# Chunk 0 of x normed tile by tile, and new order tables for one transformer layer

## The chip, the cores and the metric

The kernel runs on the eight cores of one Trainium2 chip. Each core has five engines that run their own lists of instructions and wait for one another on semaphores: TensorE (PE) for matrix products, VectorE (DVE), ScalarE (ACT), GpSimd (POOL) and SyncE (SP), which here only issues DMAs. The metric is the device time of the slowest core, in microseconds, median of the runs.

## The reference

One layer on x of shape (4, 1024, 256), all in float32: causal attention with 16 heads of 16 and low-rank projections, then a feed-forward block between two Hadamard rotations, each with a layernorm ahead of it and one behind it.

```python
def attention(x):                      # x is layernormed
    q = x @ W_DQ.T @ W_UQ.T            # (4, 1024, 256), 16 heads of 16
    c_kv = x @ W_DKV.T                 # (4, 1024, 64)
    k, v = c_kv @ W_UK.T, c_kv @ W_UV.T
    scores = where(causal, q @ k.T / 4, -inf)
    return softmax(scores) @ v @ W_O.T + b_O

def ffn(x):                            # x is layernormed
    x = fwht(x * SU_ug) / 64
    h = silu(x @ W_gate.T * scale_gate) * (x @ W_up.T * scale_up)
    return (fwht(h * SU_dp) / 64) @ W_down.T * scale_down

x = x + layernorm(attention(layernorm(x)))
x = x + layernorm(ffn(layernorm(x)))
```

## The kernel before

Two cores share a batch row. Each core has 512 queries of its own, in four groups of 128 (qt 0 to 3), and all 1024 keys of the row, in four chunks `a` of 256 (two tiles of 128 rows each). Nothing passes between cores.

For a chunk the steps are these. VectorE takes mean and variance of its two tiles (`ln1 sums`, lines 1102 to 1110), GpSimd takes the root (`ln1 root`, L882; for chunks 1 to 3 also minus the mean times the root, L952 and L957), and then the tiles are normed: chunk 0 on VectorE (`ln1 norm`, L1132), the others on ScalarE (`ln1 apply`, L1027). TensorE transposes the chunk (`xt`, L1298), and ScalarE copies it out as xT (L1014). TensorE also makes the product of the two q weights once (`wq`, L1278, from `probs`, where the weights lie first; copied out at L995), then ckv, q, k and v (L1308, L1320, L1336, L1347).

q and k are then split into three bfloat16 parts: `hi` (ScalarE, L1019), `mid` (VectorE, the rest, L1138), `cast` (ScalarE, L1022) and `low` (GpSimd, L963). SyncE copies the parts into q_stack and k_stack, rows interleaved so that one matmul forms all the partial products: six strips for each q chunk (64 KB each) and six for each k chunk (128 KB each), all at L857, three from the high part, two from the cast one and one from the low one for q, and 3, 2 and 1 for k.

The scores are formed twice. First `sa` (L1367, L1370, the mask at L1374) gives them with queries on the partitions, and VectorE reduces each piece to row maxima (L1146). sa(0) needs the strips of q 0 and k 0, sa(1) those of q 1 and k 1 as well, so 24 strips. The maxima become part of q_stack, and `st` (L1393) forms the scores again, transposed, ScalarE takes the exponential (L1059), and `pv` (L1410) multiplies with v. Behind that come W_O, the norms, the Hadamard matrix, gate and up, W_down and the stores. W_down itself is rotated ahead of time on GpSimd (`mix`, L936), TensorE (`wd`) and ScalarE (L1009).

The order of each engine's instructions is not written by hand. A class `Plan` (line 469) runs a list scheduler when the kernel is built: it has tables for how long a step takes (`took`), how long a transfer takes (`transfer`), how early a step is due (`WINDOWS`, `FOLD_FROM`, `MIX_FROM` and the like), how much later a more urgent step may start and still be preferred (`SLACK`), how many PSUM banks a kind may hold (`CAPS`), in what order the first loads are issued (`EARLY`), and how many dummy matmuls of zeros stand ahead of a step (`WARM_UP`, written at L1272 into the bank that the step itself overwrites). What comes out is a fixed list per engine; on the chip each engine runs its list in order and waits where something is missing. So a number in the tables changes nothing but the order, and `WARM_UP` the dummies.

The core of the choice, and the dummies:

```python
first = min(start for start, _ in can)
_, start, _, op = min((self.due[op] - 1e3 * STAY * (engine == "PE" and TILES.get(op[0]) == mode), start, str(op), op)
                       for start, op in can if start <= first + SLACK[engine])
...
if WARM_UP.get(op):
    pe.wait_ge(zeros_ready, 1)
    for _ in range(WARM_UP[op]):
        nc.tensor.matmul(dst[:], zeros[:, 0:P], zeros[:], start=True, stop=True)
```

## Time and profile before

| | |
|---|---|
| median of 3 runs | 158.48 us (155.94, 159.55, 158.48) |
| profiled execution | 157.22 us, span of its slowest core 155.4 us |
| spans of cores 0 to 7 | 152.4, 152.2, 152.4, 151.6, 152.6, 152.2, 151.3, 155.4 us |
| TensorE busy (page, core 7) | 143.3 us, 92% of the span |
| VectorE, ScalarE, GpSimd busy | 95.1, 75.6, 83.6 us |
| chain that ended last | PE 80%, ACT 6%, DVE 4%, DMA 4%, issue 3% |
| transfers | 12.01 MB, mean 77 GB/s |

The page is that of the slowest core, core 7. Its 40 slices show where TensorE is not full: some of the first nine, of 3.9 us each, so up to some 35 us; after that it is busy nearly all the time.

```profile
PE   6799599939999999999999999999999999999980
PEclk9999999996999999999999999999999999999998
```

The first row is TensorE's busy share in tenths, the second the clock granted to it, in tenths of full speed. A row of the timeline reads: start, duration from the first start to the last end, engine, line, operation, output and input, shape, count, and in brackets the idle time just ahead of it with what ended it.

### The profile page before, as it was taken

The numbers are of one execution on the slowest core, as the hardware profiler recorded it, in microseconds if no ns is written. First come the engines' busy times: TensorE is split into PE (matmuls) and PEld (weight loads), VectorE is DVE, ScalarE is ACT, GpSimd is POOL, SyncE is SP. The second block draws the span as 40 slices with busy tenths as digits, with TensorE's granted clock in tenths as the row PEclk, the third lists the DMA queues.
The fourth block names the chain that finished last, engine by engine and source line by source line (L and its number), as shares of the span: only waits on it lengthen the run. The fifth ranks groups of instructions, "written<-read, shape, count | busy, mean of one in ns | idle before, by whom it ended". The sixth has DMA issues, their size and how long they took to land.

```text
span 155.4 us, 4623 instructions; the slowest of 8 cores (151.3 to 155.4 us)
## 1 busy us (share of the span) xinstructions
PE 143.3 (92%) x1827; PEld 114.2 (73%) x1827; DVE 95.1 (61%) x235; ACT 75.6 (49%) x196; POOL 83.6 (54%) x156
## 2 busy tenths in 40 slices
PE   6799599939999999999999999999999999999980
PEld 2366367637654775699789777999999999899960
DVE  1462115839879979977799999766002137843353
ACT  3018935440684774624891671429989502202200
POOL 1236799999399597997863533305566603210011
PEclk9999999996999999999999999999999999999998
DMA  3776985454341699602100000000000000010000
GB/s 100 212 237 160 234 197 137 114 151 122 95 58 17 166 314 343 128 17 72 37 4 2 4 4 0 0 5 4 4 0 4 4 4 0 0 67 0 4 34 34
DMA packets 12825, 12.01 MB, mean 77 GB/s; under 512 B 1758, under 2 KB 10878, under 8 KB 12798
## 3 DMA queue, kind: packets, MB, share of 16 engines
q1 hardware_dynamic: 12804, 11.72, 28.3%
q8 instruction: 15, 0.25, 0.7%
q14 instruction: 6, 0.05, 0.1%
HBM read 6.16 MB, written 0.52 MB: 43 GB/s over the span
## 4 chain that ended last, share of the span: by engine, by line
PE 80%; ACT 6%; DVE 4%; DMA 4%; issue 3%; POOL 1%; POOLq 0%; DVEq 0%
PE psum_X L1449 19%; PE psum_X L1393 11%; PE psum_X L1410 11%; PE psum_X L1367 10%; PE psum_X L1461 7%; PE psum_X L1374 3%; PE psum_X L1435 2%; PE psum_X L1420 2%; PE psum_X L1272 2%; PE psum_X L1336 2%; PE psum_X L1320 2%; DMA xk<-x_keys 2%; PE psum_X L1308 2%; PE psum_X L1287 2%; PE psum_X L1278 2%
## 5 line engine op out<-in xcount | busy, mean ns | idle before, releaser
L1146 DVE TENSOR_REDUCE row_max<-psum_X 128x1 f32<-128x512 f32 (+3 forms) x76 | 45.2, 652 | 5.0 <-PE psum_X L1374 4.7
L1059 ACT ACTIVATE probs<-psum_X 128x512 f32<-128x512 f32 x80 | 37.7, 590 | 13.5 <-PE psum_X L1393 12.4
L1449 PE MATMUL psum_X<-hx,wug 128*128 128x128 f32 x256 | 31.7, 278 | 0.0
L1449 PEld LDWEIGHTS psum_X<-hx,wug 128*128 128x128 f32 x256 | 30.1, 192 | 0.9 <-issue 0.4
L906 POOL TENSOR_TENSOR probs<-probs,keep 128x256 f32<-128x256 f32 x32 | 23.3, 729 | 2.7
L1367 PE MATMUL psum_X<-k_stack,q_stack 96*64 96x512 bf16 (+1 forms) x160 | 21.8, 353 | 2.6 <-DMA q_stack<-q_parts 2.6
L904 POOL TENSOR_SCALAR probs<-probs 128x256 f32<-128x256 f32 x32 | 12.9, 402 | 18.0 <-ACT probs L1059 17.9
L1393 PE MATMUL psum_X<-q_stack,k_stack 99*128 99x128 bf16 (+1 forms) x320 | 20.0, 214 | 0.2 <-ACT probs L1059 0.2
L1393 PEld LDWEIGHTS psum_X<-q_stack,k_stack 99*128 99x128 bf16 x320 | 17.3, 98 | 3.6 <-issue 2.2
L1410 PE MATMUL psum_X<-probs,v_ones 128*32 128x128 f32 (+1 forms) x640 | 19.1, 264 | 0.0
L1410 PEld LDWEIGHTS psum_X<-probs,v_ones 128*32 128x32 f32 x640 | 15.9, 110 | 3.5 <-issue 2.0
L1086 ACT ACTIVATE tanh_g<-psum_X,ffn_constants 128x128 f32<-128x128 f32 x32 | 9.1, 369 | 17.6 <-PE psum_X L1449 17.6
L1367 PEld LDWEIGHTS psum_X<-k_stack,q_stack 96*64 96x64 bf16 x160 | 9.2, 113 | 8.9 <-issue 4.8
L1461 PE MATMUL psum_X<-wd,hT 128*128 128x256 f32 x64 | 14.7, 380 | 0.0
L1461 PEld LDWEIGHTS psum_X<-wd,hT 128*128 128x128 f32 x64 | 11.8, 190 | 1.4
L1374 PE MATMUL psum_X<-masks,ident 128*64 128x128 bf16 (+2 forms) x88 | 12.1, 257 | 0.0
L1272 PE MATMUL psum_X<-zeros 128*128 128x512 bf16 x31 | 11.0, 478 | 1.2 <-DVE zeros L1093 1.2
L1225 DVE SCALAR_TENSOR_TENSOR tanh_g<-tanh_g,psum_X 128x512 f32<-128x512 f32 x8 | 5.5, 684 | 10.6 <-ACT tanh_g L1086 10.6
L882 POOL TENSOR_TENSOR rstd_lnf<-var_eps_lnf,minus_half 128x1 f32<-128x1 f32 x4 | 2.2, 547 | 17.6 <-DVE var_eps_lnf L1110 17.6
L1176 DVE STREAM_TRANSPOSE xk<-psum_X 128x128 f32<-128x128 f32 x16 | 5.0, 311 | 10.0 <-PE psum_X L1410 10.0
L913 POOL TENSOR_TENSOR xk<-xk,rden 128x64 f32<-128x64 f32 x16 | 4.5, 291 | 7.2 <-DVE rden L1179 7.2
L882 POOL TENSOR_TENSOR rstd_lna<-var_eps_lna,minus_half 128x1 f32<-128x1 f32 x4 | 2.2, 559 | 9.4 <-DVE var_eps_lna L1110 9.4
(99 smaller groups left out, 196.8 us busy)
## 6 DMA issues: line engine op xcount, KB each, us to landing
k_stack<-k_parts SPq DMA_DIRECT2D x24, 128.0 KB, 2.8
q_stack<-q_parts SPq DMA_DIRECT2D x24, 64.0 KB, 2.4
xk<-x_keys SPq DMA_DIRECT2D x4, 256.0 KB, 6.7
wd<-w_down_t SPq DMA_DIRECT2D x2, 512.0 KB, 6.7
wug<-w_gate_t SPq DMA_DIRECT2D x2, 512.0 KB, 8.3
wug<-w_up_t SPq DMA_DIRECT2D x2, 512.0 KB, 9.4
probs<-w_q SPq DMA_DIRECT2D x1, 512.0 KB, 6.5
xr<-x_own SPq DMA_DIRECT2D x2, 256.0 KB, 8.6
```

The source lines that it names most:

```text
L904: nc.gpsimd.tensor_scalar(diagonal, diagonal, FINITE, 0.0, ALU.min, ALU.max).then_inc(clipped, 1)
L906: nc.gpsimd.tensor_tensor(diagonal, diagonal, keep[:].unsqueeze(1).broadcast_to((P, QUAD, G)), ALU.mult).then_inc(clipped, 1)
L1059: nc.scalar.activation(probs[:, slot, h:h + heads, first:WIDTH], scores, ACT.Exp, scale=DH ** -0.5)\
L1086: last = nc.scalar.activation(tanh_g[:, n % 2, cols], psum[bank][:, cols], ACT.Tanh, scale=scales_ug[:, JT + jt:JT + jt + 1])
L1146: nc.vector.tensor_reduce(of[:, columns], src[:, 0:pairs * keys].rearrange("p (i n) -> p i n", i=pairs), AX_X, ALU.max).then_inc(psum_take ...
L1272: nc.tensor.matmul(dst[:], zeros[:, 0:P], zeros[:], start=True, stop=True)
L1367: last = nc.tensor.matmul(to[:, 0:CK * whole].rearrange("p (a n) -> p a n", a=whole), queries, k_stack[0:KS, a:a + whole, at], start=(i == ...
L1374: last = nc.tensor.matmul(diagonal, ident16[:, G * h:G * (h + 1)], mask.unsqueeze(1).broadcast_to((P, pairs, P)), start=False, stop=True, ...
L1393: last = nc.tensor.matmul(dst[:, width * i:width * (i + 1)], k_stack[0:KM, kt // TK, at, P * (kt % TK):P * (kt % TK + 1)], q_stack[0:KM, q ...
L1410: last = nc.tensor.matmul(psum[bank][32 * h:32 * (h + 1), first:WIDTH], v_ones[:, kt, col:col + 32], probs[:, slot, h, first:WIDTH], start ...
L1449: last = nc.tensor.matmul(psum[bank][:, WIDTH * jj:WIDTH * (jj + 1)], wug[:, c, j0:j0 + P], hx[:, qt, c], start=(c == 0), stop=(c == DT - 1))
L1461: last = nc.tensor.matmul(psum[bank][:, 0:D], hT[:, qt % HIDDEN_SLOTS, jt], wd[:, jt, :], start=(jt == 0), stop=(jt == JT - 1))
```

## The change

Two things change. First, the layernorm of chunk 0 is done by tile: VectorE's statistics, aggregates and the addition of epsilon run for tile 0 and then for tile 1, GpSimd takes two roots of one column each, and each of the two norms waits for its own root. The counts that later steps wait for are shifted to fit. Second, the tables of the planner are set anew: due times, slack, the order of the early loads, the dummies, one cap (pv from 3 banks to 2), and some durations. Those of ScalarE's `ln1 apply` (560 to 1010) and `cast` (290 to 350), of VectorE's `ln1 sums` and `ln1 norm`, of GpSimd's `clip` and root, and of the transfers of the q weights and of W_down are the ones named in the change. They are the planner's numbers in ns, not times of the chip.

```diff
@@ -78,32 +78,32 @@
 
 
 WINDOWS = {
-    "project": [(-2716.3, -7090.4), (-4755.5, -5249.6), (-2039.4, -4227.4), (770.5, 2447.9)],
-    "values": [(4114.1, 7404.9), (849.2, 1882.0), (3346.6, -2175.7), (-11329.3, -11286.3)],
-    "maxima": [(-2127.0, -4553.6), (-395.1, -4784.5), (-1874.1, -555.9), (-73.4, 797.2)],
-    "scores": [(-2436.5, -4409.8), (-2119.3, -2154.1), (491.1, 1522.9), (501.7, -1173.9)],
-    "context": [(-3948.9, 2114.9), (-1796.6, 5687.2), (-11156.0, 1610.0), (-664.4, -1717.4)],
-    "ffn": [(3746.0, 7282.6), (1213.6, 3744.3), (545.0, 5518.8), (-2083.0, -11067.4)],
+    "project": [(-630.0, -4242.2), (-5357.2, -3611.9), (-2175.1, -2242.3), (-23.0, 1391.2)],
+    "values": [(7316.5, 5531.6), (5160.9, 6268.3), (1967.6, -3944.2), (-8657.7, -9468.1)],
+    "maxima": [(-3412.8, -5127.6), (-2913.7, -8076.0), (-567.8, -1140.3), (-847.4, 620.4)],
+    "scores": [(-972.2, -5666.2), (-2540.3, -1551.5), (-143.4, 1567.3), (697.4, -986.0)],
+    "context": [(-5277.9, -1754.8), (-816.3, 4869.2), (-13474.3, 462.1), (2785.0, 3695.8)],
+    "ffn": [(4414.8, 7052.8), (371.0, 4007.5), (296.6, 5685.9), (-741.3, -7271.0)],
 }
-FOLD_FROM, FOLD_STEP = 1815.3, 140.1
-MIX_FROM, MIX_STEP, LATER_FROM, D_FROM = -405.1, -248.2, -212.4, -468.8
-EARLY = [("x load", 0), ("id load",), ("uq load",), ("x load", 1), ("x load", 2), ("wdkv load",), ("mask load",), ("x load", 3), ("uv load",), ("kv load",), ("ones load",), ("h load",)]
-LATER_STEP = 22.1
-IDENT_FROM = 394.2
-STAY = 947.8
-SLACK = {"PE": 23.0, "ACT": 186.0, "DVE": 111.0, "Pool": 272.0, "SP": 1670911.0, "FFN": 1000000000.0}
+FOLD_FROM, FOLD_STEP = 2143.2, 174.8
+MIX_FROM, MIX_STEP, LATER_FROM, D_FROM = -65.0, -124.4, 35.7, -273.7
+EARLY = [("x load", 0), ("id load",), ("uq load",), ("x load", 1), ("x load", 3), ("wdkv load",), ("ones load",), ("x load", 2), ("h load",), ("uv load",), ("kv load",), ("mask load",)]
+LATER_STEP = 2.6
+IDENT_FROM = 1269.2
+STAY = 1320.0
+SLACK = {"PE": 19.0, "ACT": 160.0, "DVE": 169.0, "Pool": 656.0, "SP": 71.0, "FFN": 1000000000.0}
 
 
 TAIL = {"PE": 205.0, "ACT": 140.0, "DVE": 125.0, "Pool": 95.0, "SP": 100.0}
 SWITCH = 95.0
 PERIOD, BUSY = 3413.0, (0.76, 0.44)
 
-WARM_UP = {("xt", 0): 9, ("xt", 1): 5, ("xt", 2): 2, ("ckv", 0): 2, ("q", 1, 0): 5, ("wq",): 3, ("v", 0, 0): 2, ("v", 1, 0): 1, ("v", 2, 0): 1, ("v", 3, 0): 1}
+WARM_UP = {("xt", 0): 17, ("xt", 1): 6, ("ckv", 1): 2, ("ckv", 2): 1, ("k", 1, 0): 1, ("q", 1, 0): 4}
 
 ROWS = {"sa": 0.72, "st": 0.76, "k": 0.5, "v": 0.5}
 TILES = {"pv": "128x32", "sa": "128x64", "ckv": "128x64", "k": "64x128", "v": "64x128"}
 
-CAPS = {"sa": 4, "st": 4, "gu": 7, "pv": 3}
+CAPS = {"sa": 4, "st": 4, "gu": 7, "pv": 2}
 
 NOT_BEFORE = ("mix", "signs", "signed", "w load", "g load", "s load", "s spread", "o load", "xr load", "d load", "more ones load")
 
@@ -220,7 +220,7 @@
 
 
 BY_QUERIES = {
-    "wo": (0, 865), "x2t": (0, 225), "had": (0, 960), "x2t copy": (52, 214), "had copy": (52, 214), "shifted": (0, 420),
+    "wo": (0, 865), "x2t": (0, 225), "had": (0, 960), "x2t copy": (52, 214), "had copy": (52, 214), "shifted": (0, 500),
     "turn": (200, 330), "back": (90, 145), "wo add": (66, 860), "lna sums": (0, 220), "lna add": (0, 515),
     "lnx sums": (60, 620), "x2": (0, 330),
 }
@@ -251,7 +251,11 @@
     if kind == "tanh":
         return PER * (WIDTH / 1.2 + 52)
     if kind == "ln1 root":
-        return 1100 if op[1] else 600
+        return 1100 if op[1] else 560
+    if kind == "ln1 sums":
+        return 1050 if op[1] else 1280
+    if kind == "ln1 norm":
+        return 420
     if kind in BY_QUERIES:
         fixed, each = BY_QUERIES[kind]
         return fixed + each * WIDTH / P
@@ -260,9 +264,9 @@
         "wq": 1730, "wd": 880,
         "xt copy": 480, "hi": 278, "ckv copy": 180, "v copy": 282,
         "wq copy": 800, "wd scale": 850, "max hi": 160, "max cast": 510, "signed": 1140,
-        "ln1 sums": 1050, "ln1 norm": 650, "ln1 apply": 560, "mid": 350, "cast": 290, "join": 128, "max rest": 200,
+        "ln1 sums": 1050, "ln1 norm": 650, "ln1 apply": 1010, "mid": 350, "cast": 350, "join": 128, "max rest": 200,
         "gate": 610, "up": 610, "dn sums": 770, "dn centre": 540, "add": 420,
-        "mix": 1220, "signs": 1440, "share": 330, "keep": 250, "clip": 1250, "ident": 250, "low": 630, "max low": 310, "ln1 root": 600, "lna root": 600, "lna shift": 800,
+        "mix": 1220, "signs": 1440, "share": 330, "keep": 250, "clip": 1100, "ident": 250, "low": 630, "max low": 310, "ln1 root": 600, "lna root": 600, "lna shift": 800,
         "lnx root": 600, "lnf root": 600, "wd fold": 1360,
         "x load": 500, "xr load": 620, "uq load": 480, "kv load": 480, "uv load": 480, "wdkv load": 480, "id load": 480, "h load": 420, "mask load": 480, "ones load": 620, "more ones load": 620,
         "w load": 620, "g load": 620, "d load": 620, "s load": 1130, "s spread": 1130, "o load": 500, "strips": 0,
@@ -275,8 +279,10 @@
     kind = op[0]
     if kind == "strips":
         return (210, 430)[op[1]] * copies(op[1], op[3])
-    return {"x load": 900, "uq load": 2700, "kv load": 500, "uv load": 500, "wdkv load": 330, "id load": 1300, "h load": 400, "mask load": 250, "ones load": 800, "more ones load": 800, "w load": 1950,
-            "g load": 1950, "d load": 2150, "s load": 150, "s spread": 2000, "o load": 900, "xr load": 1100, "max load": 100, "out": 420}[kind]
+    if op == ("x load", 0):
+        return 1200
+    return {"x load": 850, "uq load": 3300, "kv load": 500, "uv load": 500, "wdkv load": 330, "id load": 1300, "h load": 400, "mask load": 250, "ones load": 800, "more ones load": 800, "w load": 2050,
+            "g load": 2050, "d load": 2700, "s load": 150, "s spread": 2600, "o load": 900, "xr load": 1100, "max load": 100, "out": 420}[kind]
 
 
 WAY = (1100, 550)
@@ -946,14 +952,17 @@
                     last.then_inc(dp_folded, 1)
                 if kind == "ln1 root":
                     a, = rest_
-                    pool.wait_ge(summed["ln1"], turn[("ln1 sums",) + rest_] + 1)
                     tiles = slice(TK * a, TK * (a + 1))
+                    if not a:
+                        for t in range(TK):
+                            pool.wait_ge(summed["ln1"], t + 1)
+                            root("ln1", slice(t, t + 1))
                     if a:
+                        pool.wait_ge(summed["ln1"], turn[("ln1 sums",) + rest_] + TK)
                         nc.gpsimd.tensor_scalar(minus_mean1[:, tiles], mv["ln1"][:, tiles, 0], -1.0, None, ALU.mult).then_inc(scaled_mean, 1)
-                    root("ln1", tiles)
-                    if a:
+                        root("ln1", tiles)
                         pool.wait_ge(scaled_mean, 2 * rooted_ln1 + 1)
-                        pool.wait_ge(rooted["ln1"], n + 1)
+                        pool.wait_ge(rooted["ln1"], n + TK)
                         nc.gpsimd.tensor_tensor(minus_mean1[:, tiles], minus_mean1[:, tiles], rstd["ln1"][:, tiles], ALU.mult)\
                           .then_inc(scaled_mean, 1)
                         rooted_ln1 += 1
@@ -1119,16 +1128,17 @@
                 if kind == "ln1 sums":
                     a, = rest_
                     dve.wait_ge(xk_loaded[a], 16)
-                    tiles = range(TK * a, TK * (a + 1))
-                    for t in tiles:
-                        last = moments("ln1", t, xk[:, t, :])
-                    done = step_done(last)
-                    dve.wait_ge(dve_done, done)
-                    aggregate("ln1", slice(TK * a, TK * (a + 1)))
+                    groups = [range(TK * a, TK * (a + 1))] if a else [range(t, t + 1) for t in range(TK)]
+                    for tiles in groups:
+                        for t in tiles:
+                            last = moments("ln1", t, xk[:, t, :])
+                        done = step_done(last)
+                        dve.wait_ge(dve_done, done)
+                        aggregate("ln1", slice(tiles.start, tiles.stop))
                 if kind == "ln1 norm":
                     a, = rest_
-                    dve.wait_ge(rooted["ln1"], turn[("ln1 root",) + rest_] + 1)
-                    for t in range(TK * a, TK * (a + 1)):
+                    for t in range(TK):
+                        dve.wait_ge(rooted["ln1"], t + 1)
                         nc.vector.tensor_scalar(xk[:, t, :], xk[:, t, :], mv["ln1"][:, t, 0:1], rstd["ln1"][:, t:t + 1],
                                                 ALU.subtract, ALU.mult).then_inc(xn_ready[a], 1)
                 if kind == "mid":
```

What the new tables make of the orders is seen in the programs. On TensorE, from the start of the program through the projections of chunk 0 to the dummies of chunk 1, before:

```order
L1272 MATMUL psum_X<-zeros 128x512 x9
L1298 MATMUL psum_X<-first_weights,xk 128x128 x4
L1272 MATMUL psum_X<-zeros 128x512 x3
L1278 MATMUL psum_X<-probs 128x256 x4
L1272 MATMUL psum_X<-zeros 128x512 x2
L1308 MATMUL psum_X<-xT,first_weights 64x128 x4
L1320 MATMUL psum_X<-xT,wq 128x128 x4
L1272 MATMUL psum_X<-zeros 128x512 x2
L1347 MATMUL psum_X<-first_weights,ckvT 128x256 x2
L1336 MATMUL psum_X<-ckvT,first_weights 128x128 x4
L1272 MATMUL psum_X<-zeros 128x512 x5
L1298 MATMUL psum_X<-first_weights,xk 128x128 x4
```

The same place of the changed program (its lines are numbered ten higher; zeros are the dummies, probs the weights of q):

```order
L1282 MATMUL psum_X<-zeros 128x512 x17
L1308 MATMUL psum_X<-first_weights,xk 128x128 x4
L1288 MATMUL psum_X<-probs 128x256 x4
L1318 MATMUL psum_X<-xT,first_weights 64x128 x4
L1330 MATMUL psum_X<-xT,wq 128x128 x4
L1357 MATMUL psum_X<-first_weights,ckvT 128x256 x2
L1346 MATMUL psum_X<-ckvT,first_weights 128x128 x4
L1282 MATMUL psum_X<-zeros 128x512 x6
L1308 MATMUL psum_X<-first_weights,xk 128x128 x4
```

All dummies of the opening now stand ahead of the first transposes or behind the values of chunk 0; none is left ahead of wq, ckv or v. The count over the whole program is 31 in both.

On ScalarE, from the copy of wq to the copy of the next xT, before (the applies at L1027 are those of chunks 1, 2 and 3 in turn):

```order
L995 ACTIVATE wq<-psum_X 128x512
L1031 ACTIVATE ckvT<-psum_X 128x128
L1027 ACTIVATE xk<-xk,minus_mean,rstd_ln 128x256 x2
L1019 ACTIVATE q_parts<-psum_X 128x256
L1027 ACTIVATE xk<-xk,minus_mean,rstd_ln 128x256 x2
L1022 ACTIVATE q_parts<-rest 128x256
L1037 ACTIVATE v_ones<-psum_X 128x16x16
L1019 ACTIVATE k_parts<-psum_X 128x256 x2
L1027 ACTIVATE xk<-xk,minus_mean,rstd_ln 128x256 x2
L1022 ACTIVATE k_parts<-rest 128x256 x2
L1037 ACTIVATE v_ones<-psum_X 128x16x16
L1014 ACTIVATE xT<-psum_X 128x2x256
```

After:

```order
L1004 ACTIVATE wq<-psum_X 128x512
L1040 ACTIVATE ckvT<-psum_X 128x128
L1036 ACTIVATE xk<-xk,minus_mean,rstd_ln 128x256 x2
L1028 ACTIVATE q_parts<-psum_X 128x256
L1031 ACTIVATE q_parts<-rest 128x256
L1046 ACTIVATE v_ones<-psum_X 128x16x16
L1028 ACTIVATE k_parts<-psum_X 128x256 x2
L1036 ACTIVATE xk<-xk,minus_mean,rstd_ln 128x256 x2
L1031 ACTIVATE k_parts<-rest 128x256 x2
L1023 ACTIVATE xT<-psum_X 128x2x256
```

The apply of chunk 2 has moved from between the two parts of q to between the two parts of k, and the apply of chunk 3 to a place further on. The apply of chunk 1 still stands ahead of q's high part.

On SyncE, from the loads of W_down to the strips of chunk 2, before:

```order
L839 DMA wd<-w_down_t 128x4x256 x2
L857 DMA q_stack<-q_parts 16x8x256 x3
L857 DMA k_stack<-k_parts 16x8x512 x6
L857 DMA q_stack<-q_parts 16x8x256 x6
L857 DMA k_stack<-k_parts 16x8x512 x6
L857 DMA q_stack<-q_parts 16x8x256 x3
L857 DMA k_stack<-k_parts 16x8x512 x3
```

After:

```order
L845 DMA wd<-w_down_t 128x4x256 x2
L863 DMA q_stack<-q_parts 16x8x256 x5
L863 DMA k_stack<-k_parts 16x8x512 x6
L863 DMA q_stack<-q_parts 16x8x256 x7
L863 DMA k_stack<-k_parts 16x8x512 x6
L863 DMA q_stack<-q_parts 16x8x256 x3
L863 DMA k_stack<-k_parts 16x8x512 x3
```

In both, the first 24 strips are those of q 0, k 0, q 1 and k 1. Before, the last of them belongs to q 1 (the three of q ahead of the last line: two cast, one low); now the three of q behind the second six of k belong to chunk 2, and the last of the 24 is one of k 1. The loads ahead of these rows go x 0, identity, q weights, x 1, x 2, W_DKV, mask, x 3, W_UV, W_UK, ones, Hadamard before, and x 0, identity, q weights, x 1, x 3, W_DKV, ones, x 2, Hadamard, W_UV, W_UK, mask now.

Further on, `q` of chunk 3 comes ahead of the `st` steps of group 0, these steps stand in one block behind sa(1) instead of among its pieces, `k` of chunk 3 and its strips come later, and `wd` earlier. From the first W_down product on, TensorE's lists are the same.

## Rows read from the trace of the kernel before

**Rows 1.** Spans of three cores, with the mean granted clock.

```profile
core 4: 152.6 us, clock 0.994
core 5: 152.2 us, clock 0.994
core 7: 155.4 us, clock 0.984
```

**Rows 2.** Windows, core 7: length, busy (count) of PE, PEld, DVE, ACT, POOL; PEclk, DMA, GB/s.

```profile
34.00:36.00 2.00, 2.00 (x42) 2.00 (x38) 1.84 (x4) 0.00 (x0) 2.00 (x2) 0.63 0.33 87
36.00:38.00 2.00, 2.00 (x24) 1.51 (x19) 1.96 (x5) 0.28 (x1) 2.00 (x3) 0.52 0.62 172
...
38.00:60.00 22.00, 21.38 (x321) 13.82 (x324) 18.88 (x44) 15.09 (x38) 15.96 (x32) 1.00 0.56 150
...
60.00:147.00 87.00, 87.00 (x1254) 76.48 (x1247) 55.39 (x134) 43.41 (x112) 40.32 (x79) 1.00 0.09 24
```

**Rows 3.** Timeline of TensorE, core 7: the opening, and the start of sa(1).

```profile
1.18 4.02 PE L1272 MATMUL psum_X<-zeros 128*128 128x512 bf16 x9 [1.18 <-DVE zeros L1093]
6.30 1.09 PE L1298 MATMUL psum_X<-first_weights,xk 128*128 128x128 f32 x4 [1.10 <-DVE xk L1132]
...
8.46 2.96 PE L1278 MATMUL psum_X<-probs 128*128 128x256 f32 x8
...
33.71 0.30 PE L1367 MATMUL psum_X<-k_stack,q_stack 96*64 96x256 bf16 x2 [2.61 <-DMA q_stack<-q_parts]
```

**Rows 4.** Timeline of TensorE, core 5: the start of sa(1).

```profile
31.89 0.30 PE L1367 MATMUL psum_X<-k_stack,q_stack 96*64 96x256 bf16 x2 [0.81 <-issue]
```

**Rows 5.** Timeline of TensorE, core 4: the opening.

```profile
6.04 0.67 PE L1298 MATMUL psum_X<-first_weights,xk 128*128 128x128 f32 x4 [1.34 <-DVE xk L1132]
...
7.55 1.99 PE L1278 MATMUL psum_X<-probs 128*128 128x256 f32 x8 [0.19 <-DMA probs<-w_q]
...
17.22 0.66 PE L1308 MATMUL psum_X<-xT,first_weights 128*64 128x128 f32 x8 [1.87 <-ACT xT L1014]
```

**Rows 6.** Timeline of SyncE's issues, core 7: three of the five groups of strips.

```profile
14.04 1.93 SPq L857 DMA_DIRECT2D q_stack<-q_parts  x3
...
23.65 5.94 SPq L857 DMA_DIRECT2D k_stack<-k_parts  x6
29.63 1.83 SPq L857 DMA_DIRECT2D q_stack<-q_parts  x3
```

**Rows 7.** Timeline of SyncE's issues, core 5: two groups of six strips.

```profile
19.90 4.85 SPq L857 DMA_DIRECT2D q_stack<-q_parts  x6
24.80 3.72 SPq L857 DMA_DIRECT2D k_stack<-k_parts  x6
```

**Rows 8.** Timeline of ScalarE, core 7, ahead of the first strip.

```profile
12.49 0.28 ACT L1031 ACTIVATE ckvT<-psum_X 128x128 f32<-128x128 f32 x1 [0.43 <-PE psum_X L1308]
12.66 1.08 ACT L1027 ACTIVATE xk<-xk,minus_mean,rstd_ln 128x256 f32<-128x256 f32 x2
13.64 0.37 ACT L1019 ACTIVATE q_parts<-psum_X 128x256 bf16<-128x256 f32 x1
```

**Rows 9.** Timeline of ScalarE, core 4: the apply of chunk 1.

```profile
11.28 1.09 ACT L1027 ACTIVATE xk<-xk,minus_mean,rstd_ln 128x256 f32<-128x256 f32 x2 [0.40 <-POOL minus_mean L957]
```

**Rows 10.** Timeline of SyncE's issues, core 4: the first strips.

```profile
12.67 1.96 SPq L857 DMA_DIRECT2D q_stack<-q_parts  x3
```

**Rows 11.** Timelines of VectorE and GpSimd, core 7: norms of chunks 0 and 1.

```profile
3.62 0.75 DVE L1102 BATCH_NORM_STATS2 stats_ln<-xk 128x6 f32<-128x256 f32 x2 [2.49 <-DMA xk<-x_keys]
...
5.01 0.70 POOL L882 TENSOR_TENSOR rstd_ln<-var_eps_ln,minus_half 128x2 f32<-128x2 f32 x1 [3.79 <-DVE var_eps_ln L1110]
...
11.21 0.19 POOL L957 TENSOR_TENSOR minus_mean<-minus_mean,rstd_ln 128x2 f32<-128x2 f32 x1
```

**Rows 12.** Page, DMA issues: output, input, count, KB each, median us to landing.

```profile
k_stack<-k_parts SPq DMA_DIRECT2D x24, 128.0 KB, 2.8
q_stack<-q_parts SPq DMA_DIRECT2D x24, 64.0 KB, 2.4
```

## The prediction

> **What bounds the kernel now.** I read the spans of the cores first. Core 7 is the slowest and sets the time: 155.4 us against 152.2 on its neighbour core 5 [rows 1]. The profiled execution took 157.22 us, so 1.8 us lie around the span; it is 1.26 below the median of 158.48.
>
> Second, the windows of core 7 [rows 2]. From 60 to 147 us TensorE is busy for 87.00 of 87.00 us, and the diff leaves the work of that stretch as it is. From 38 to 60 it is busy for 21.38 of 22.00. So the whole of what can be won on the path lies ahead of 38 us: what starts there earlier ends earlier by as much. The same view shows something else in 34 to 38 us: a granted clock of 0.63 and then 0.52, where it is 1.00 otherwise.
>
> Third, the timeline of TensorE [rows 3]. The first piece of the second score group, sa(1), starts at 33.71 on core 7 after 2.61 us without work, and waits for the DMA into q_stack. Core 5 starts the same piece at 31.89 after 0.81 [rows 4]. So core 7 starts 1.82 later than core 5, but its span is 3.2 longer: the other 1.4 is what the half clock cost. On core 4 a pause of 1.87 at 17.22 [rows 5] is followed by matmuls of the usual length, so not every pause brings the clock down.
>
> Fourth, what makes that strip late: SyncE's timeline [rows 6]. The strips are issued back to back, from 14.04 to 31.46 on core 7: 24 of them stand ahead of sa(1), and the last group of three ends at 29.63 + 1.83. Six strips take 3.72 on core 5, 0.62 each, and six others 4.85 [rows 7]; one group of six on core 7 took 5.94 [rows 6], so one issue in it was about 2.2 us too long. So the start of sa(1) is the issue of the first strip, plus 24 issues, plus the way of the last strip, and the opening is bound by SyncE, not by TensorE.
>
> Fifth, what starts the strips. On core 7 the first waits for the cast of q's high part, at 13.64 [rows 8]; that follows the two applies of chunk 1's norm at 12.66 on ScalarE, and these stand behind the copy of ckv at 12.49. On core 4 the apply starts at 11.28, when GpSimd gives minus_mean [rows 9], and the first strip is issued at 12.67 [rows 10], 1.37 earlier. The difference between the two cores is TensorE's speed in the opening: the first transposes take 1.09 on core 7 and 0.67 on core 4, the product wq 2.96 and 1.99 [rows 3, 5]. Core 7 runs them at the lower of TensorE's two speeds (the nine dummies ahead, 4.02 us or 447 ns each, have not raised it), core 4 at the higher.
>
> **The change, part by part.**
>
> *Chunk 0 tile by tile.* Now two statistics take 0.75 from 3.62, and the root of both columns starts at 5.01 and takes 0.70 [rows 11]. The norm is ready for the first transpose at 6.30. By tile, the first tile's root can start some 0.4 earlier (half of the 0.75), and a second root is added: 0 to 0.70, as two columns cost 0.70. I expect the second tile within 0.3 of now either way. It is covered: 17 dummies instead of 9 now stand ahead of the transposes. If eight more ran at 447 ns, TensorE would be held until 1.18 + 17 x 0.447 = 8.8; if they ran at half of that, until about 7.0. Taken: nothing, bounds 0 and +0.3 if the cover is gone. Late next is then not the norm but wq, which waits for its weights: it begins at 7.55 on core 4 [rows 5], at 8.46 on core 7 [rows 3].
>
> *The dummies, first part of the sum.* With 17 dummies in one row TensorE is without a pause from 1.18 to past 7 us, so I expect wq at core 4's 1.99 instead of 2.96 on every core: −0.97. The three dummies ahead of wq and the two ahead of ckv are gone. Those ahead of wq ran beside the load of its weights; of the 0.43 that ScalarE waits for ckv's matmuls [rows 8] I take 0.2 away for the other two. So ckv's copy comes about 1.2 earlier, at 11.3. There the next bound is met: minus_mean on core 7 is ready at 11.21 + 0.19 = 11.40 [rows 11]. The apply starts at 11.45 instead of 12.66: **−1.2** on core 7 (bounds: 0, if TensorE stays slow, and −1.4, core 4's strip start). On core 4 and its like nothing is won.
>
> *ScalarE's order.* The apply of chunk 2 no longer stands between the cast of q's high part and the cast of its rest; it comes behind k's. The middle strips of q may be issued directly after the first three, which the SyncE order now asks for. Since SyncE was already issuing back to back, this wins nothing on it: 0. Six k strips still follow, and k's high parts move up with q's.
>
> *SyncE's order.* The same 24 strips precede sa(1). x3, the ones and the hada table are loaded ahead of uv and kv; the four chunks of x and the weights of q still come ahead of the weights for k, which SyncE issues one place later. Bounds 0 and +0.6 (an issue, 0.62 by the strips); taken 0, since nothing on ScalarE waits for k ahead of the first strips. The last of the 24 is now a strip of k_stack, 128 KB, median 2.8 us to landing, instead of one of q_stack, 64 KB, 2.4 [rows 12]: **+0.4**, bounds 0 and +0.4.
>
> *The long issue.* I keep it where it is: 0. Bounds −2.2 (it vanishes) and 0. The row shows six strips at 5.94 where core 5 needs 3.72 [rows 6, 7]; I take the long one for a fetch of SyncE's next instructions, which no row here proves. The Trainium skill, Runtime: NRT & Kernel Launch, section "Instruction fetch mechanics", says that a sequencer fetches its next block through its own DMA queue while it runs the present one, at a cost mostly hidden. If that held here, sa(1) on core 7 would start 2.2 earlier than I put it; the row stands against it, so the sum goes by the row.
>
> *The later order.* The first exponentials' matmuls (st of group 0) come in a block behind sa(1), q of chunk 3 ahead of them, k of chunk 3 later. TensorE's pauses in 38 to 60 us sum to 0.62 on core 7 [rows 2]: no more can be won there. A wait of TensorE for ScalarE in the opening costs 1.87 at most [rows 5]; a new one would be put at that. Between these ends I take 0, since the same instructions fill the same banks and 97% of the stretch is busy.
>
> **The sum.** −1.2 + 0.4 = −0.8 for the start of sa(1) on core 7: 32.9 instead of 33.7. The half clock behind it stays as now, since the pause stays of the same kind. Span 155.4 − 0.8 = 154.6, time 157.2 − 0.8 = **156.4 us**; against the median of 158.48 this is 1.3% less.
>
> **The rivals.**
>
> *A, no core is hit.* If no core has a long issue of 2.2 us ahead of sa(1), the slowest core is one like core 5 or 4 (152.2 and 152.6 [rows 1]), the former 0.8 earlier, the latter not: span 152.0 to 152.6, time 153.8 to 154.4. For it: seven of the eight cores are so now. Against it: a shorter long issue lies in core 5's rows too (4.85 for six [rows 7]), so eight cores draw for the longest. Faster by 2.6%.
>
> *B, the pause before sa(1) lowers the clock for longer.* TensorE gets through the opening faster than SyncE: wq 1.0 earlier and fewer dummies in between, while the strips come only 0.8 earlier. The pause on core 7 then grows from 2.61 towards 3.3, and other cores, at 0.8 now, towards 1.5 to 2. Core 7 has paid 1.4 for its stretch at half clock; a second such stretch gives −0.8 + 1.4 = +0.6, time 157.8, two more +2.0, 159.2: slower than before. It decides once the added stretch costs more than the 0.8 won. For it: the clock fell right after the longest pause; against it: 1.87 on core 4 did nothing. The Trainium skill, TensorE: Matmul & The Clock Gate, section "Loop structure matters more than you think", says the same in general: matmuls that each wait for a transfer run cold. By that rule the time would be the 157.8 to 159.2 of this rival, and rows 2 agree for one core.
>
> *C, the start doesn't move.* If the speed of TensorE does not rise by wq, or the 17 dummies hold TensorE to 8.8 and wq with it, the opening keeps its length: 157.2 to 157.6 with the +0.4.
>
> **How the numbers follow.** Forecast 0.45, A 0.22, B 0.18, C 0.15. Two per cent, 3.2 us, is about what a measurement of this kernel can tell from no change; the three runs of before alone lie 3.6 apart. Faster by more than that means below 155.3: A and 0.05 of the forecast, 0.27. Slower by more means above 161.6 by the median, or 160.4 by the profiled execution: the far end of B, of C with a new wait of 1.9, and of the runs themselves: 0.10. Within: 0.63. The range goes from 153.5 (A, with 0.3 for the later order) to 159.4 (B); the forecast alone spans 155.2 to 157.6.
>
> **What would show it.** In the profile of the changed kernel: the first transposes at 0.67 and wq at about 2.0 on every core; the apply of chunk 1 right behind minus_mean; the first strip at about 12.8 on all cores; 24 strips at 0.62 each and one longer issue; the start of sa(1) near 32.9 on the slowest core and near 31 on the others, with pauses of 1 to 3 us ahead of it. A granted clock below 1 behind sa(1) on several cores would be B. A first strip later than 13.5 on core 7, or a TensorE with pauses after 60 us, would make the forecast wrong.

## The result, and the profile after

The changed kernel took 159.23 us in the median of four runs (159.15 to 160.49), the kernel before 157.62 beside it: 1.0182 times as long, interval 1.0117 to 1.0246. A second comparison, below, gave 1.0101 (1.0048 to 1.0153). So it is slower by one to two per cent, where a gain of 1.3% was forecast. The profiled execution took 159.21 us, its slowest core 157.4.

Spans by core, answering to [rows 1]; the slowest is now core 0:

```profile
core 0: 157.4 us, clock 0.972
core 1: 152.1 us, clock 0.993
...
core 5: 153.5 us, clock 0.996
...
core 7: 154.3 us, clock 1.000
```

The opening on TensorE, core 7, and the start of sa(1), answering to [rows 3]:

```profile
6.59 0.60 PE L1308 MATMUL psum_X<-first_weights,xk 128*128 128x128 f32 x4
7.85 1.99 PE L1288 MATMUL psum_X<-probs 128*128 128x256 f32 x8 [0.65 <-DMA probs<-w_q]
11.63 0.66 PE L1318 MATMUL psum_X<-xT,first_weights 128*64 128x128 f32 x8 [1.79 <-DMA first_weights<-w_first]
...
32.21 0.30 PE L1377 MATMUL psum_X<-k_stack,q_stack 96*64 96x256 bf16 x2 [1.28 <-DMA k_stack<-k_parts]
```

wq is at the high speed now, 1.99 instead of 2.96. But behind it stands a wait that was not there before: 1.79 us for W_DKV (first_weights) ahead of ckv. ScalarE's rows on core 7, answering to [rows 8], show what is left of the gain, and SyncE's the first strips:

```profile
12.50 1.08 ACT L1036 ACTIVATE xk<-xk,minus_mean,rstd_ln 128x256 f32<-128x256 f32 x2
13.48 0.37 ACT L1028 ACTIVATE q_parts<-psum_X 128x256 bf16<-128x256 f32 x1
```

```profile
13.88 3.19 SPq L863 DMA_DIRECT2D q_stack<-q_parts  x5
```

The apply starts at 12.50 instead of 12.66 and the first strip at 13.88 instead of 14.04: 0.16 won, not 1.2. On six of the other cores the apply starts as soon as GpSimd gives minus_mean, as here on core 2:

```profile
12.80 1.09 ACT L1036 ACTIVATE xk<-xk,minus_mean,rstd_ln 128x256 f32<-128x256 f32 x2 [0.49 <-POOL minus_mean L966]
```

minus_mean is ready at 11.8 in the median of the cores, where it was 11.4 before, so that a faster TensorE wins little there.

On core 0 the pause ahead of sa(1) is 3.67 us, and the windows behind it, answering to [rows 2], run at half clock for some six us:

```profile
33.11 0.43 PE L1377 MATMUL psum_X<-k_stack,q_stack 96*64 96x256 bf16 x2 [3.67 <-DMA k_stack<-k_parts]
```

```profile
32.00:34.00 2.00, 0.89 (x14) 0.92 (x16) 0.21 (x1) 0.00 (x0) 1.92 (x3) 0.66 0.45 114
34.00:36.00 2.00, 2.00 (x32) 1.99 (x30) 2.00 (x5) 0.00 (x0) 2.00 (x2) 0.50 0.52 134
36.00:38.00 2.00, 2.00 (x24) 1.55 (x20) 1.47 (x4) 0.28 (x1) 2.00 (x3) 0.50 0.28 74
38.00:40.00 2.00, 2.00 (x17) 1.03 (x16) 1.03 (x3) 0.66 (x2) 0.62 (x1) 0.63 0.48 127
```

The group of seven strips that makes core 0 wait took 7.09 us, where 7 x 0.62 = 4.3 would do: the long issue again.

```profile
19.85 7.09 SPq L863 DMA_DIRECT2D q_stack<-q_parts  x7
```

Two things lie further on, where the prediction had put nothing. On core 6, TensorE waits for strips of q 2 ahead of the third score group and for the maxima ahead of st of group 1:

```profile
40.77 1.27 PE L1377 MATMUL psum_X<-k_stack,q_stack 96*64 96x512 bf16 x10 [0.58 <-DMA q_stack<-q_parts]
...
48.59 1.17 PE L1403 MATMUL psum_X<-q_stack,k_stack 99*128 99x128 bf16 x20 [0.90 <-DMA q_stack<-max_parts]
```

SyncE's issues on the same core say why the maxima are late: five strips of q 3 (three at 40.14, two at 44.29) stand ahead of their loads.

```profile
40.14 1.84 SPq L863 DMA_DIRECT2D q_stack<-q_parts  x3
42.02 0.63 SPq L853 DMA_DIRECT2D scale_dp<-few_rows  x1
42.69 1.55 SPq L853 DMA_DIRECT2D bo<-few_rows  x1
44.29 1.34 SPq L863 DMA_DIRECT2D q_stack<-q_parts  x2
45.67 1.57 SPq L870 DMA_DIRECT2D q_stack<-max_parts  x2
```

In the kernel before, core 5 issues these loads at 44.09, 12.2 behind its sa(1) at 31.89 [rows 4]; here it is 45.67 − 30.34 = 15.3 behind core 6's. Over the eight cores it is 12.0 to 13.7 before and 14.1 to 15.4 now.

```profile
44.09 1.58 SPq L864 DMA_DIRECT2D q_stack<-max_parts  x2
```

And the last stretch, with no pause above 0.3 us in it, is longer. These are the first gate and up matmuls on core 5, before and after:

```profile
64.46 1.60 PE L1449 MATMUL psum_X<-hx,wug 128*128 128x128 f32 x12
```

```profile
65.28 1.16 PE L1459 MATMUL psum_X<-hx,wug 128*128 128x128 f32 x8
```

To the end of the core's span it is 152.2 − 64.5 = 87.7 before and 153.5 − 65.3 = 88.2 now; on all eight cores 87.6 to 87.8 before and 88.1 to 88.2 now.

The 0.5 can be placed. What stands ahead of the prediction says that TensorE's lists are the same from the first W_down product on. They are not: they agree only from the last four gate and up steps of group 2 on. These are the first and the second W_down product on core 5, before and after:

```profile
103.50 1.97 PE L1461 MATMUL psum_X<-wd,hT 128*128 128x256 f32 x8
...
127.31 3.62 PE L1461 MATMUL psum_X<-wd,hT 128*128 128x256 f32 x16
```

```profile
104.30 1.95 PE L1471 MATMUL psum_X<-wd,hT 128*128 128x256 f32 x8
...
128.67 3.62 PE L1471 MATMUL psum_X<-wd,hT 128*128 128x256 f32 x16
```

Between them lie 23.8 us before and 24.4 now; on every core of every profile it is 23.8 with the old order and 24.4 with the new one. From the first gate and up matmul to the first W_down product it is 39.0 both times, although eight matmuls of st that stood ahead of that product now stand behind it, where they take about 0.36. So some 0.3 is lost ahead of the first W_down product and some 0.2 behind it, where TensorE changes 21 times from one kind of product to another instead of 18 times. Which of the moves costs the time is not shown.

So I cut the span into three stages by rows of the timeline of TensorE that mean the same work in every kernel: to the first matmul of sa(1), from there to the first gate and up matmul, from there to the end. The table has the median of the eight cores of each profiled execution, and ahead of it the first strip's issue. The sum moved by 0.3 + 0.8 + 0.5.

| kernel | first strip | sa(1) starts | to gate and up | to the end | ratio to before (interval) |
|---|---|---|---|---|---|
| before | 13.56 | 31.25 | 33.18 | 87.67 | 1 |
| changed | 13.31 | 31.58 | 33.98 | 88.14 | 1.0182 (1.0117–1.0246) |
| e9, changed again | 13.42 | 31.63 | 34.73 | 88.14 | 1.0101 (1.0048–1.0153) |
| e4, norm undone | 13.16 | 31.61 | 33.87 | 88.14 | 1.0101 (1.0023–1.0178) |
| e2, W_DKV earlier | 13.29 | 31.64 | 34.50 | 88.16 | 1.0155 (1.0060–1.0251) |
| e3, dummies in the pause | 13.18 | 32.48 | 33.65 | 88.45 | 1.0126 (1.0043–1.0209) |
| e1, maxima first | 12.99 | 31.68 | 34.66 | 88.34 | 1.0047 (1.0000–1.0094) |
| e7, q 3 back | 13.28 | 31.76 | 33.90 | 88.14 | 1.0076 (1.0043–1.0109) |
| e10, old end | 13.17 | 31.64 | 34.34 | 87.60 | 1.0185 (1.0110–1.0261) |
| e13, both back | 13.49 | 31.49 | 33.50 | 87.93 | 0.9969 (0.9925–1.0014) |
| e14, before with both | 13.47 | 31.20 | 36.36 | 88.17 | 1.0173 (1.0092–1.0255) |
| e6, before with the new rest | 12.79 | 31.65 | 34.82 | 88.15 | 1.0229 (1.0138–1.0319) |
| e5, new opening, old rest | 12.88 | 31.45 | 34.55 | 87.63 | 1.0168 (1.0081–1.0255) |
| e11, e5 with q 2 back | 12.71 | 31.72 | 34.38 | 87.64 | 1.0017 (0.9960–1.0074) |
| e8, before with the dummies | 13.04 | 30.63 | 33.81 | 87.66 | 1.0062 (1.0022–1.0101) |
| e12, and hi of q 0 first | 12.49 | 30.43 | 33.77 | 87.63 | 0.9996 (0.9949–1.0043) |

Ratios less than half a per cent apart can't be told apart. The stages are the finer measure, but the time is that of the slowest core, and one core at half clock moves it (by some 1.5 us on core 7 before and 2.2 on core 0 now, against like cores in the middle stage) and a median by little. The profiled executions of e12 and e14 fell among the slow runs, which the ratios leave out, so that their stages count for less than their ratios.

In both profiled executions one core alone has half clock behind sa(1), core 7 before and core 0 now. The other seven have a median span of 152.2 before and 153.5 now, so 1.3 of the 2.0 between the slowest cores lies on cores that were not hit.

The record also has the span of each core in every run. The median core, averaged over the runs that a ratio is taken from, is longer than that of the kernel before by 2.6 us in e9, 1.7 in e4, 1.2 in e7, 1.3 in e11, 0.6 in e13 and 2.9 in e14, and shorter by 0.5 in e8. By this measure e13 takes back most of the loss and not all of it.

### The profile page after: what moved, and what is told of

Its sections match the earlier page's. It is cut to its first block, busy times and chain, and to the rows that moved or that the text cites. A ratio compares the mean times of both kernels' runs of the same rounds, so it can differ in the third digit from the quotient of the medians.

```text
span 157.4 us, 4626 instructions; the slowest of 8 cores (152.1 to 157.4 us)
## 1 busy us (share of the span) xinstructions
PE 143.8 (91%) x1827; PEld 114.7 (73%) x1827; DVE 95.9 (61%) x236; ACT 75.4 (48%) x196; POOL 84.0 (53%) x157
## 4 chain that ended last, share of the span: by engine, by line
PE 71%; DMA 7%; POOL 5%; DVE 5%; issue 4%; ACT 4%; SPq 2%; POOLq 0%; DVEq 0%
PE psum_X L1459 16%; PE psum_X L1420 11%; PE psum_X L1377 11%; PE psum_X L1403 10%; PE psum_X L1471 7%; DMA xk<-x_keys 5%; PE psum_X L1384 3%; PE psum_X L1297 3%; PE psum_X L1445 3%; PE psum_X L1430 2%; DMA k_stack<-k_parts 2%; PE psum_X L1380 2%; PE psum_X L1330 1%; PE psum_X L1346 1%; POOL k_parts L972 1%
## 5 line engine op out<-in xcount | busy, mean ns | idle before, releaser
L1459 PE MATMUL psum_X<-hx,wug 128*128 128x128 f32 x256 | 32.2, 279 | 0.0
L1377 PE MATMUL psum_X<-k_stack,q_stack 96*64 96x512 bf16 (+1 forms) x160 | 22.4, 361 | 3.8 <-DMA k_stack<-k_parts 3.7
L1420 PE MATMUL psum_X<-probs,v_ones 128*32 128x128 f32 (+1 forms) x640 | 18.5, 264 | 0.1
L1471 PEld LDWEIGHTS psum_X<-wd,hT 128*128 128x128 f32 x64 | 11.8, 190 | 1.4
L1282 PE MATMUL psum_X<-zeros 128*128 128x512 bf16 x31 | 9.7, 459 | 1.2 <-DVE zeros L1102 1.2
L1282 PEld LDWEIGHTS psum_X<-zeros 128*128 128x128 bf16 x31 | 3.3, 114 | 5.8 <-issue 3.2
```

The source lines that it names most:

```text
L1377: last = nc.tensor.matmul(to[:, 0:CK * whole].rearrange("p (a n) -> p a n", a=whole), queries, k_stack[0:KS, a:a + whole, at], start=(i == ...
L1420: last = nc.tensor.matmul(psum[bank][32 * h:32 * (h + 1), first:WIDTH], v_ones[:, kt, col:col + 32], probs[:, slot, h, first:WIDTH], start ...
L1459: last = nc.tensor.matmul(psum[bank][:, WIDTH * jj:WIDTH * (jj + 1)], wug[:, c, j0:j0 + P], hx[:, qt, c], start=(c == 0), stop=(c == DT - 1))
L1471: last = nc.tensor.matmul(psum[bank][:, 0:D], hT[:, qt % HIDDEN_SLOTS, jt], wd[:, jt, :], start=(jt == 0), stop=(jt == JT - 1))
```

## The experiments

Orders were changed in the planner's finished lists, so that nothing else moved: either one step at a time,

```diff
+        ops = self.program["SP"]
+        ops.remove(('max load', 1))
+        ops.insert(ops.index(('strips', 0, 3, 0)), ('max load', 1))
```

or by whole lists that the planner must follow (it then only gives out the PSUM banks):

```diff
+FORCED = {"PE": [
...
-        for op in waiting:
+        for op in [op for op in FORCED[engine][len(self.program[engine]):][:1] if op in waiting]:
```

**e1.** The three lines above, and the same for the spread of the scales.

> The changed kernel with one thing undone on SyncE: the two loads of the maxima of group 1 into q_stack (and the spread of the scales ahead of them) are issued ahead of the five strips of q 3 again, as they were before. The strips theory: the five strips, some 0.62 us each, put off the maxima's loads from about 12.2 us behind the start of sa(1) to about 14.7, st of group 1 waits for them, and from sa(1) to the end every core takes about 1.7 us longer than before (120.3 before, about 122 now). So here the loads come at about 12 again and the stretch from sa(1) to the end is 120.3 to 121; the time falls by 1.0 to 1.7, to about 157.8. Rival, the clock theory: what cost the time is the half clock behind the pause ahead of sa(1); then st of group 1 waits less but the time stays within 0.4 of the changed kernel. Rival, the order theory: TensorE's other moves behind sa(1) cost it, and the stretch stays at about 122 though st of group 1 no longer waits.

1.0047. The wait for the maxima is gone, and the next one is there: the five strips now stood ahead of W_O's load, and four cores wait for that, core 4 the longest. (Such a row says who waits for what, the us in total, how often, and the longest.)

```profile
PE psum_X L1436 <- DMA wo<-w_o_t: 2.1, 1, 2.1
```

So the stage did not fall (34.66): the strips had been moved from one wait into another. The time is somewhat lower, but its interval overlaps that of the changed kernel.

**e2.** `('wdkv load',)` ahead of `('x load', 1)` on SyncE.

> The changed kernel with the load of W_DKV one chunk of x and more earlier: right behind the weights of q, ahead of x 1 and x 3. The load theory: with wq done by about 10 us, TensorE waits 0.7 to 1.8 us for W_DKV ahead of ckv of chunk 0 on five of eight cores (1.79 on core 7), which eats the 1.2 that the warm wq won; here that wait is gone, ckv's copy comes at about 11, the first strip at 12.7 to 13.0 on all cores instead of 12.2 to 14.2, and sa(1) starts 0.5 to 1 earlier on those five. On the time: up to 0.5 less, if the slowest core is one of those, and nothing if the pause ahead of sa(1) and its half clock decide. Rival: chunk 1 of x, now 64 KB later, puts off the norm of chunk 1 by as much as W_DKV wins, and the first strip stays at 13.3 on average.

The rival held. The first strip stayed at 13.29; the waits for W_DKV went, those for the weights of q stayed (1.0 to 1.4 on four cores) and those for the k weights (0.5 to 1.1 on five) came. On all eight cores ScalarE now waits for minus_mean ahead of the apply of chunk 1, 0.5 to 2.2 us, so that the norm of chunk 1 is the bound of the first strip.

**e3.** Eight dummies in the pause:

```diff
+DUMMIES = {**WARM_UP, ("sa", 1, 2, 0, 384, 0): 8}
...
-                if WARM_UP.get(op):
+                if DUMMIES.get(op):
...
```

> The changed kernel with 8 more dummies of zeros ahead of the first piece of sa(1), about 1.7 us at full clock, in the pause in which TensorE waits for the strips (0.8 to 3.7 us in the profiled run of the changed kernel). The order of all other instructions is the same. The clock theory: a long pause ahead of sa(1) is followed by a granted clock of 0.5 to 0.66 for 4 to 8 us, on one or two cores of each run, and this sets the slowest core; then here no core, or fewer, fall below 0.985, and the slowest span goes from 157.4 to 154.5 to 155.5, the time to about 157. Cores with a pause below 1.7 get up to 0.9 later. Rival: the half clock has nothing to do with the pause; then clocks near 0.972 remain and the time goes up by 0.3 to 0.9.

Half of it held: no core of the profiled execution was at half clock behind sa(1), and the stage behind it is shorter than in the changed kernel (33.65 against 33.98 and 34.73). But sa(1) starts 0.9 later (32.48), and the time does not fall. Since the dummies put off sa(1) on every core, this run does not show by itself how much of the loss is the clock's; the seven cores that were not hit show that most of it is not.

**e4.** The norm of chunk 0 as before, all else changed.

```diff
...
-                        for t in range(TK):
-                            pool.wait_ge(summed["ln1"], t + 1)
-                            root("ln1", slice(t, t + 1))
...
+                    root("ln1", tiles)
...
```

> The changed kernel with the layernorm of chunk 0 as it was: statistics of both tiles, one root of two columns, one wait; all orders and dummies stay those of the change. All theories but one: no difference, because the 17 dummies hold TensorE until 6.6 to 7.7 us and the norm of chunk 0 is ready by 6.5; the time is within 0.5 of the changed kernel. The rival, that the tile by tile norm itself costs or wins something: the root of chunk 1 or the first transposes move by more than 0.3 us and the first strip with them.

No difference in any stage beyond what two profiles of one kernel differ by: the norm by tile is hidden, as all theories but the rival had it.

**e5 and e6.** Whole lists, cut at sa(1) on each engine: the new opening with the old rest, and the reverse.

> The changed code and its dummies and norm by tile, with its orders up to sa(1) and the orders of the kernel before from there on, written out as fixed lists for the five engines. The theory of the second half: what the change loses lies behind the start of sa(1), where every core needs 120.7 to 122.2 us to its end instead of 119.8 to 121.2. So here the stretch is back at 119.8 to 121.2, cores at full clock end at about 152.2, and the time is within 0.6 of before (157.4 to 158.2). Rival, the theory of the opening: the earlier TensorE meets longer waits for strips, its clock falls more often, and this costs the time; then this kernel is as slow as the change, about 159.2.

> The reverse: the kernel before with its dummies, norm and orders up to sa(1), and the orders of the change from there on. The theory of the second half: from sa(1) to the end each core takes 120.7 to 122.2, st of group 1 waits for the maxima's loads behind five strips of q 3, and the time is 1.0 to 1.6 above before, about 159. The theory of the opening: no slower than before, 157.4 to 158.2.

e6 is slow as the theory of the second half says (1.0229, end 88.15), but its size is not that of the change: all eight cores pause ahead of the third score group, 0.6 to 1.6 us, where three cores of the changed kernel do, 0.4 to 0.9. e5 has the old end (87.63), but is slow as well, against it. Its waits on core 3 point to a cause: st of group 0 waits, put to issue.

```profile
PE psum_X L1512 <- issue: 2.4, 1, 2.4
```

The new opening puts three strips of q 2 ahead of the maxima of group 0, and e11 tests whether that is it. In the changed kernel st of group 0 stands behind sa(1) and does not notice.

**e11.** e5 with the strips of q 2 behind these loads.

> The kernel with the new opening and the old orders behind sa(1) again (it was 1.7% slower than before), now with the six strips of q 2 behind the maxima's loads of group 0 as before, where the new opening had put three of them (1.9 us of issues) ahead of them. If the strips made that kernel slow, because st of group 0, which the old order has among the pieces of sa(1), waited 0.7 to 2.4 us for its maxima, then this wait is gone: from sa(1) to the first W_O 21.1 instead of 22.8, to gate and up 11.5 to 12.6, to the end 87.65, and the time comes back to that of before within 0.5. If the opening itself is what costs (pauses and half clock ahead of sa(1)), it stays 1% or more above.

1.0017: that wait is gone, and by the time of the slowest core the new opening then costs nothing that can be measured. The median core is still 1.3 us longer than before, and the stage did not come back as far as expected (34.38): on five cores, 1.2 us go to a wait of pv for GpSimd that the kernel before does not have.

**e7.** The strips of q 3 behind all loads, as before.

```diff
+        ops.remove(('strips', 0, 3, 0))
+        ops.insert(ops.index(('strips', 1, 3, 0)), ('strips', 0, 3, 0))
...
```

> The changed kernel with one thing undone on SyncE: the five strips of q 3 come behind the loads of W_O, of the ones and of the gate and up weights, as before, instead of ahead of the maxima of group 1 and of W_O. The earlier trial that moved them only behind the maxima's loads turned the wait for the maxima (0.2 to 0.9 us) into one for W_O (0.5 to 2.1). If SyncE's row is what costs the time behind sa(1), both waits are gone here, the stretch from sa(1) to the end falls by 0.5 to 1.0 on each core, and the time to about 158.4. If TensorE's own order behind sa(1) costs it, the stretch stays at 120.7 to 122.2 and the time at 159.2.

1.0076, against 1.0101 and 1.0182. No core waits for the maxima or for W_O any more, but TensorE has other pauses, at 57 to 60 us, that the trace puts to issue (0.3 to 1.3 on six cores), and the stage stays at 33.90.

**e10.** Whole lists: the old ones from the first gate and up matmul on.

> The changed kernel with the orders of the kernel before on all engines from the first gate and up matmul on; everything ahead of it as changed. The theory that the later order costs by itself, without any pause that a trace names: from the first gate and up matmul to the end every core takes 87.6 to 87.8 instead of 88.1, so 0.4 to 0.5 less, the rest as in the changed kernel; the time 0.3 to 0.5 below it. Rival: the 0.45 come from what is left over from ahead (a late max load, k of chunk 3 late), and stay at 88.1.

The stage did as said: 87.60, 0.54 less. The time did not show it (1.0185): the other stages varied by more. On core 1, the slowest at 158.9, a pause of 1.9 near 61 us that the trace puts to issue is followed by half clock for some six us.

**e13 and e14.** Both together: undone in the changed kernel, and put into the kernel before.

> The changed kernel with both places of the later order undone: the five strips of q 3 behind the loads of W_O and of the gate and up weights, and the orders of the kernel before on all engines from the first gate and up matmul on. The theory of the later order: from sa(1) to the first gate and up matmul 33.5 to 34.0 us on the mean of the cores instead of 34.2 to 34.5, from there to the end 87.65 instead of 88.14, and the time 0.7 to 1.0 us less than the changed kernel: 0 to 0.6% above the kernel before. The theory of the opening (its longer pauses ahead of sa(0) and sa(1) and the half clock behind them): the stages change as said but the time stays 1% above before.

> The kernel before with only these two put in: the five strips of q 3 ahead of the maxima's loads of group 1 on SyncE, as the change has them, and the orders of the change on all engines from the first gate and up matmul on; the opening and the rest as before. The theory of the later order: st of group 1 waits 0.5 to 1.5 us for its maxima, the end takes 88.1 instead of 87.7, and the time is 0.6 to 1.2% above the kernel before. The theory of the opening: within 0.3% of before.

e13 is level with before (0.9969, interval 0.9925 to 1.0014), with the whole new opening in it. It differs from e10 in the place of q 3's strips alone, and the stage to gate and up is 33.50 instead of 34.34. Its end of 87.93 is a mixture: cores 4 to 7 have 87.5 to 87.7, cores 0 to 3 88.2 to 88.5, with a granted clock of 0.81 near 74 us. e14 is 1.7% slower with the old opening; all eight cores wait 1.0 to 3.1 us for the maxima of group 1, on core 4:

```profile
PE psum_X L1502 <- DMA q_stack<-max_parts: 3.1, 1, 3.1
```

Its wait is longer than in the changed kernel: the loads come 14.4 to 17.0 behind sa(1) and TensorE comes to st of group 1 at 16.0 to 16.8, where the changed kernel has 14.1 to 15.4 and 16.7 to 17.6. So its size is not that of the change; its sign and place are.

**e8 and e12.** The dummies alone in the kernel before; then also the high part of q 0 ahead of the apply of chunk 1 on ScalarE.

> The kernel before with only the dummies of the change: 17 ahead of the first transposes, none ahead of wq, ckv and v of chunk 0, 6 ahead of those of chunk 1 and so on; all orders, loads and the norm as before. The step on the dummies in the prediction: the first transposes take 0.60 to 0.67 and wq 2.0 on all cores, the first strip is issued about 0.6 to 1.2 earlier on the cores that are late now (13.4 to 14.0), so 12.6 to 12.9, and the time is 0.3 to 0.8 below before. Rival: the wait for the weights of q and for W_DKV takes the place of the slow matmuls, the first strip stays at 13.3 on average, as in the changed kernel, and the time within 0.4 of before.

> An attempt at a faster one: the kernel before with the dummies of the change, and on ScalarE the high part of q 0 ahead of the apply of chunk 1 (the applies of chunks 2 and 3 later, behind k's high parts and ahead of q 1's). If the strips' row on SyncE is the bound of the opening, the first strip comes at 12.2 to 12.6 instead of 13.1 (with the dummies alone) and 13.4 (before), sa(1) starts at about 30.2 on average instead of 30.7, and the cores end 0.5 earlier than with the dummies alone: mean span about 152.2 against 152.7 and 152.5 to 153.3 before. The time itself hangs on the core that is hit by a long issue or a half clock: between 0.5 above and 1.5 below before.

In e8 wq takes 1.9 to 2.0 on all cores and sa(1) starts 0.6 earlier (30.63), but on four cores TensorE then pauses 0.8 to 2.4 us near 58, and the time is not better (1.0062), though the median core is 0.5 shorter. e12 has the earliest strips (12.49) and the earliest sa(1), and is level with before (0.9996). Neither is a version that beats it beyond the interval.

**e9.** The changed kernel again.

> The changed kernel itself, once more and beside the same runs of the kernel before as the three that follow. If the four runs of the first comparison are right, it is 1.0 to 1.8% slower than before; mean of the stages over the cores as there: sa(1) starts at about 31.6 us, from there to the first matmul of W_O 21.9, from there to the first of gate and up 12.3, and from there to the end 88.1 on every core (before: 31.5, 21.4, 11.9 and 87.7).

1.0101, with the first and the last stage of the first run; the middle one is 34.73 instead of 33.98, so two profiles of one kernel differ by 0.75 there. With e4, which has the same orders and 1.0101 too, the loss is nearer to 1% than to 2%.

## Why the prediction was wrong, point by point

- *The later order, taken as 0.* This is the step that failed. The later order costs 0.5 in the last stage on every core, without a long pause: the prediction's premise that the diff leaves the work from 60 us on as it is, so that what starts earlier ends earlier by as much, did not hold. Ahead of that the stage is 0.8 longer, of which the maxima behind q 3's strips are 0.3 to 0.9 on six of the eight cores; how much of this 0.8 is the order's is less certain, as two profiles of the changed kernel differ by 0.75 there, and e8 and e12, with the old order, have 33.8. Undoing both brings the time level with before (e13, by the median core all but 0.6), undoing one alone does not (e7, 1.0076; e10, 1.0185), and putting them in makes the kernel before slower (e14). The step argued from TensorE's list and its idle time, 0.62 us, so it asked what could be won. What could be lost was bounded at 1.9 and then dropped, and SyncE's row, on which five strips had come ahead of the maxima's loads, was read only up to the 24th strip.
- *The dummies, −1.2 on core 7.* wq at full speed came as said, 1.9 to 2.0 on all cores. The term was mis-sized: it measured −0.16 there and −0.25 in the median. The wait for W_DKV, 1.79 on core 7, was hidden by the slow wq, and the sum did not ask when the next load lands; on six other cores it is minus_mean that holds the apply, the bound that the prediction named but put at 11.40. A first strip later than 13.5 on core 7, which the prediction named as a sign against itself, came (13.88).
- *The last strip, +0.4.* Right in the median: from the issue of the 24th strip to sa(1) core 5 needs 31.33 − 28.82 = 2.5 instead of 31.89 − 29.83 = 2.1. On core 7 it is 2.5 instead of 2.8.
- *The norm by tile, 0.* Right (e4).
- *The long issue stays.* On core 7, for which the sum was made, it did not: from the first to the 24th issue it takes 15.8 instead of 16.8, and its sa(1) comes at 32.21, earlier than the 32.9 of the forecast, by luck and not by the sum's terms. It came on core 0, with seven strips in 7.09. The prediction took it for a fetch, which no row proved. In both traces each of the eight cores has, beside its longest issue, a packet of 16 KB on an instruction queue: 2.34 us from 25.60 on core 7 before, where the issue lasts from 25.53 to 28.37, and 2.44 from 21.54 on core 0 now, with 21.61 to 24.40. That the two go together is shown, and that one causes the other is not.
- *Rival B.* It came on core 0: a pause of 3.67 and half clock for six us; its price of 157.8 to 159.2 is near the measured time. But it is not the main reason why the change is slower: e13 keeps the opening, has such a core too (core 0) and is not slower, and the seven cores without half clock are 1.3 longer. The Trainium skill, TensorE: Matmul & The Clock Gate, section "Loop structure matters more than you think", has matmuls that each wait long for a transfer run cold; core 0's windows, behind one wait of 3.67, agree with it, at a granted clock of 0.50. Behind the waits of 0.8 to 1.3 for strips ahead of sa(1) on cores 2 to 7 the granted clock stayed at 1.00.
- *Rivals A and C.* Neither came: core 0 had the long issue, and wq ran at the higher speed on all cores, with the 17 dummies done by 7.7 at the latest.

## What to carry to other kernels

When a table moves instructions on many engines, each one that moves on a queue is to be followed to what stands behind it, and to who waits for that, through the whole program and not only up to the bound that one has found. A stretch in which an engine is always busy can still become longer when its own order changes: idle time bounds what a new order may win, not what it may lose. And a load that lands unnoticed behind slow work is the next bound as soon as that work is made fast.

## What had not been expected of the hardware

TensorE has pauses put to issue at 57 to 62 us, some 27 to 29 us behind sa(1), with nearly every order of the work: 0.7 to 1.0 on three cores before, up to 2.4 in e8. What they wait for no row shows. They come while the gate and up weights are loading (their landings lie between 51 and 64 us), and that was not tried apart.
